# A gather queue in a graph network: the wait for landed rows moved to the start of each second chunk

**Profile.** How to read it: one execution, slowest core, us unless ns; L and a number is a source line. 1 busy time by engine, 2 the same in 40 slices (tenths; PEclk the granted TensorE clock), 3 DMA queues, 4 the chain that set the end, 5 groups by cost and what they waited for, 6 DMA issues and landing times.

```text
span 9061.0 us, 146989 instructions
## 1 busy us (share of the span) xinstructions
PE 5687.2 (63%) x23750; PEld 3991.2 (44%) x23751; DVE 3034.2 (33%) x7227; ACT 1223.9 (14%) x2511; POOL 6351.5 (70%) x6737
## 2 busy tenths in 40 slices
PE   4666636667787777867787677854455444544555
PEld 2444425634454444534454444533444344433444
DVE  3444474522333223422333233432223122332222
ACT  2111106611121111211111111100000000000000
POOL 3666646467776777767776777757776777767776
PEclk8567759889998899988998888865555555555556
DMA  6888845333333333333333333322222222212222
GB/s 168 247 245 254 245 146 150 104 104 102 107 109 96 103 103 108 108 94 103 107 107 96 104 103 104 105 57 53 56 56 53 53 54 54 57 49 53 54 58 53
DMA packets 948141, 946.65 MB, mean 104 GB/s; under 512 B 414507, under 2 KB 681958, under 8 KB 947556
## 3 DMA queue, kind: packets, MB, share of 16 engines
q0 software_dynamic: 213248, 462.82, 18.7%
q1 hardware_dynamic: 627032, 393.23, 16.1%
q10 hardware_dynamic: 107788, 89.93, 3.0%
HBM read 799.72 MB, written 152.12 MB: 105 GB/s over the span
## 4 chain that ended last, share of the span: by engine, by line
POOL 34%; issue 28%; DMA 24%; PE 8%; DVE 3%; SPq 1%; POOLq 1%; DVEq 0%; ACT 0%; ACTq 0%
POOL rows L784 31%; DMA rows<-node_rows,idx 16%; DMA sums<-kv_rows,idx 6%; PE ps_big L1014 3%; POOL sums L784 3%; PE ps_seg L935 2%; DMA rows<-value_rows_by_edge 1%; POOLq L352 1%; PE ps_big L935 1%; DMA kv_rows<-gate 1%; PE ps_mm L959 0%; POOL rows L809 0%; PE ps_t L1002 0%; SPq L510 0%; PE ps_t L947 0%
## 5 line engine op out<-in xcount | busy, mean ns | idle before, releaser
L784 POOL DMA_INDIRECT rows<-node_rows,idx x5488 | 5323.6, 970 | 1912.8 <-issue 1474.4
L1525 DVE SCALAR_TENSOR_TENSOR onehots<-iota_f,win_base,dst_ch 128x512 f32<-128x512 f32 x1722 | 1296.2, 753 | 4948.7 <-PE ps_seg L935 4752.5
L935 PE MATMUL ps_seg<-rows,onehots 128*128 x6864 | 1533.6, 398 | 1698.4 <-POOLq L775 1503.9
L935 PEld LDWEIGHTS ps_seg<-rows,onehots 128*128 128x128 f32 x6864 | 1341.8, 292 | 1882.8 <-issue 1877.7
L1014 PE MATMUL ps_big<-q_res,ident 128*128 (+1 forms) x1960 | 1158.6, 676 | 841.0 <-POOLq L775 809.8
L935 PEld LDWEIGHTS ps_seg<-onehots 128*128 128x128 f32 x7840 | 1134.8, 209 | 742.1 <-issue 520.4
L935 PE MATMUL ps_seg<-onehots 128*128 128x128 f32 x7840 | 1128.9, 291 | 186.5 <-DVE sums L1545 186.5
L1014 PE MATMUL ps_big<-rows,ident 128*128 (+1 forms) x1960 | 1131.5, 662 | 0.0
L1233 ACT ACTIVATE onehots<-ps_big 128x512 f32<-128x512 f32 x980 | 584.9, 597 | 3348.4 <-PE ps_big L1014 3348.4
L784 POOL DMA_INDIRECT sums<-kv_rows,idx x784 | 763.9, 974 | 354.0 <-issue 221.7
L1014 PEld LDWEIGHTS ps_big<-q_res,ident 128*128 128x128 f32 x1960 | 323.3, 206 | 933.3 <-issue 926.2
(11 more groups left out here) (205 smaller groups left out, 2526.7 us busy)
## 6 DMA issues: line engine op xcount, KB each, us to landing
q_res<-gates_by_edge SPq DMA_DIRECT2D x784, 256.0 KB
rows<-node_rows,idx POOLq DMA_INDIRECT x5488
rows<-dst_padded SPq DMA_DIRECT2D x196, 256.0 KB, 4.6
value_rows_by_edge<-sums SPq DMA_DIRECT2D x196, 256.0 KB, 3.1
gates_by_edge<-gate ACTq DMA_DIRECT2D x196, 256.0 KB
rows<-value_rows_by_edge SPq DMA_DIRECT2D x196, 256.0 KB, 3.2
node_rows<-h_res ACTq DMA_DIRECT2D x49, 448.0 KB
sums<-kv_rows,idx POOLq DMA_INDIRECT x784
```

The source lines that it names most:

```text
L784: pool.indirect_dma_start(target[:, r, j, :], None, table, bass.IndirectOffsetOnAxis(ap=idx[:, half, r, j:j + 1], axis=0)).then_inc(rows_l ...
L935: last = nc.tensor.matmul(banks[u % len(banks)][:, 0:width], onehots[:, u, j, :], rhs(j), start=j == 0, stop=j == J - 1)
L1525: V.scalar_tensor_tensor(onehots[:, u, :, :], of_window_.rearrange("p (a n) -> p a n", a=1).to_broadcast([P, J, P]), win_base[:, ds(w, 1)] ...
```

**Timings so far.**

- median of three runs: 9072.02 us (9068.2 to 9080.81)
- profiled execution: 9062.8 us, span 9061.0 us
- GpSimd busy: 6351.5 us (70%)
- TensorE matmuls busy: 5687.2 us (63%)
- VectorE busy: 3034.2 us (33%)
- GpSimd in one stretch of an edge layer, 4000 to 5000 us: 734.71 us busy, 756 instructions, DMA 38%
- GpSimd in one stretch of a convolution, 7000 to 8000 us: 747.34 us busy, 767 instructions, DMA 21%
- first pass, 400 to 800 us: GpSimd 272.77 us busy, DMA 85%
- TensorE's summing matmuls (L935) waiting for L775, 5850 us to the end: 1503.9 us, 539 times

**Reference program.**

```python
# attention layer (first pass gathers k and v rows by src)
score = einsum('ehd,ehd->eh', q[dst], k[src]) * rel_pri / SQRT_DK
m = v[src] * softmax_by_dst(score)[:, :, None]
t = segment_sum(m, dst)
# four layers with edge gates
for l in range(4):
    msg = relu(x[src] + ea)
    agg = segment_sum(msg, dst)
    ...
# two graph convolutions and a linear graph layer
out = segment_sum(h[src] * norm[:, None], col)
```

**Modification.** At chunks with an even place in the loop (the first of a pass left out), GpSimd tells of the chunk before ahead of its first gather, and so ahead of the wait for a free slot. At odd chunks the telling stays between the third and the fourth gather. The number of gathers, of tellings and their amounts is the same.

```diff
                     if r == 0:
                         pool.wait_ge(idx_loaded[half], (pairs_before + pair + 1) * 16)
+                    def tell_before():
+                        tell_rows((r - 1) % RING, turn if r >= 1 else turn - 1)
+
+                    pair_begins = n % 2 == 0
+                    if pair_begins and not is_first(c):
+                        tell_before()
                     wait_alone(pool, "pool", slot_free, before * RING + c + 1)
                     for j in range(J):
                         pool.indirect_dma_start(
                             target[:, r, j, :], None, table,
                             bass.IndirectOffsetOnAxis(ap=idx[:, half, r, j:j + 1], axis=0)).then_inc(rows_landed[r], 16)
-                        if j == J - 2 and not is_first(c):
-                            tell_rows((r - 1) % RING, turn if r >= 1 else turn - 1)
+                        if j == J - 2 and not pair_begins:
+                            tell_before()
```

**After the run.** Slower: a run takes 21.2% more time than it did.

The changed kernel takes 10995.89 us (median of 8 runs, 10981.24 to 11006.14) against 9071.54 us before: 1924 us more, a ratio of 1.2121 (95% interval 1.2108 to 1.2134). The forecast was 11080 us, in 10600 to 11400.

A forecast was written before the change was run, and what follows sets the result against it. The prediction took GpSimd's gathers to bound the kernel. Onto 9071.54 us it added 1325 to 1865 us for node-row passes, leaning upper, and 200 to 350 us for the first pass: 11080 us, range 10600 to 11400.

The forecast's parts named there:

- the path was GpSimd's, and every stop would count: Whole loop: GpSimd's gathers set the pace, TensorE mostly waits for rows, and all the added waiting lies on the end-setting path.
- The price of a stop in a pass of node rows: Seven node-row passes: each drain stretches the 1.25 us between gathers to 3.2 to 4.0; 679 drains cost 1325 to 1865 us.
- a lean to the upper half: Node-row passes: the loss was expected in the upper half of 1325 to 1865 us.
- The first pass, 200 to 350 us: First pass, double rows: landings of 4 to 5 us, some 3 to 4 us per drain, less existing waits: 200 to 350 us.
- telling earlier gives nothing back: Consumers of the rows: they wait for landings, so earlier telling was claimed to return no time.
- The strongest way out: After each drain: eight gathers start without the 0.30 us gap, returning 2.4 us, leaving about 9070 us; within 0.2% given 0.02.

**Why the prediction was right.**

**The main cause.** The change makes GpSimd wait, at every second chunk, until nothing is in flight, and GpSimd's gathers were the pace of the program. In a pass of node rows the gathers follow each other every 1.25 us; after the change GpSimd stands idle for 2.5 us before each eighth one instead of 0.30. There are 679 such stops in seven passes and 97 in the first. Node rows lost 1660 us and the first pass 266, together 1926 of the 1929 us by which the profiled span grew. A kernel with that wait alone, and the telling left in its old place, took 11003.92 us beside 10995.89 with the whole change. A kernel that told at the very places of the change, but of the chunk two back, took 8979.43 us beside 9072 before. So it is the landing in flight that costs, not the place of the wait or the time of the telling.

**That the path was GpSimd's, and every stop would count.** Right. The forecast read this from a gather row whose idle time was nearly all a fixed gap, and from a TensorE that waited for rows. With a stop at every chunk the seven passes lost 3339 us for 1365 stops and with one at every second chunk 1660 us for 679, 2.45 us each in both (2.43 and 2.35 in idle time alone): no ring slot and no consumer took up any of it.

**The price of a stop in a pass of node rows, 1.95 to 2.75 us, with a lean to the upper half.** The forecast added the landing of the last gather (2.47 to 3.24 us) and 0.75 us until the next one starts, and took off the 1.25 us that lie between two gathers anyway. The range held the measured 2.45, but two terms were off against each other, so that the whole forecast came within 84 us is partly luck. The lean rested on the last gather of the program, which landed 3.24 us after its start; the drained gathers landed after 2.45 to 2.5 us in most stops, as those with others behind them do. The step from the landing to the next gather's start was put at 0.75 us, and took 0.95 to 1.0: 0.75 for the issue, as in the one stop of the kernel before that the forecast had read, and the rest for the telling and the slot's wait, which now stand in a row with it. The typical stop therefore costs 2.5 - 0.3 = 2.2 us. What is missing to 2.45, about a quarter of a microsecond each on the mean, is longer stops in the layers with edge gates (2.66 us on the mean, beside 2.49 in the convolutions), somewhat larger gaps behind the stop (0.37 us on the mean), and 66 us of longer gathers (5323.6 to 5389.6 us busy). The wait for the gates, which the telling includes in those layers, is not what makes the stops longer: with a bare wait for the rows in its place they were 2.85 us. The longer gathers aren't tied to the change: with the wait alone the same gathers were busy for 5293.1 us.

The Trainium skill ("DMA: Bandwidth & Descriptors", section "Anatomy of one DMA — SWDGE (gpsimd) path") puts a DMA from GpSimd at about 2.0 us fixed plus bytes over 436e3, most of the fixed part being the confirmation that the last byte has landed. For the 64 KB of one node-row gather that makes 2.15 us, an estimate from that page. The trace shows 2.45 us, 0.3 more, of which GpSimd itself is busy for 0.94; the measured figure is the one used here.

**The first pass, 200 to 350 us.** Right at 266. The forecast took a landing at 4 to 5 us, a stop at 3 to 4 us more than before, and less the waits that were there already. The working was loose: its own landing, with 0.75 to the next start and less the 1.25 between gathers, makes 3.5 to 4.5 us a stop. The stops had a median of 4.3 us and a mean of 4.14, so 3.84 us more than the fixed gap; the landings that they waited for had a median of 4.3 us, and about one in ten took 5.1 us or longer. And 97 us of waits that the kernel before already had at its fourth gathers fell away: its median gap there went from 0.7 to 0.30 us.

**That telling earlier gives nothing back.** Right in the passes of node rows: with the same stops they took 8658 us with the telling moved ahead and 8641 with it left in its old place. Telling one chunk later in the whole program changed little there either (7003 us beside 6998 before). In the first pass the two kernels with the same stops took 1373 and 1408 us; that difference rests on one profile each and was not followed up.

**The strongest way out, that the 0.30 us gap is back pressure of gathers in flight and vanishes after a drain.** It did not happen: the gathers behind a stop keep their 0.30 us (the first of them 0.37 on the mean), also with a stop at every chunk.

**What to carry to other kernels.**

An issuing engine that sets the pace must never wait for its own latest transfer: put the wait behind enough later issues to outlast a landing, and count the price as landing plus restart less the normal pitch (here 3.45 - 1.25 us), times the number of stops. How many issues are enough depends on the load: three gathers of 1.25 us covered node rows, which landed in about 2.5 us, but not always the double rows of the first pass, where telling of the chunk two back removed 95 us of waiting that nobody had put on the account. One gather of cover hid little more than its own length: with one gather left to run at each wait, the stop fell from 2.50 to 1.10 us and the kernel took 10016.37 us. The loss can therefore be estimated by counting the issues that still run while the transfer lands: for node rows that gave 645 us, and their idle time grew by 697.

**What the hardware showed that was not expected.**

- A wait that was met late costs more than its lateness: from the landing to the next gather's start it took about 1.0 us, 0.75 of it after the last wait was met, where gathers that are queued ahead follow each other with 0.30 us.
- In the first pass the stop depends on how many gathers went before it: 4.3 us after eight, 2.8 us after four. The mean load differs little: the DMA engines were busy 70% of the time from 400 to 1000 us with stops at every second chunk, and 64% with stops at every chunk. But the other transfers' packets in the traces come in bursts. In the 2.5 us behind the start of the eighth gather they kept the DMA engines 63% busy, behind that of the fourth, in the same kernel, 24%, and with stops at every chunk 14%; the gathers landed after medians of 4.3, 2.9 and 2.8 us. So the longer landing goes along with the traffic of the other transfers; a longer backlog of gathers goes along with it too, and neither was varied alone.
- The last gather of the program landed 3.24 us after its start in the kernel before, where about 2.5 us is usual in the middle of a pass. It is not alone: the last gather of each of the seven passes of node rows landed after 3.10 to 3.35 us. Of the 512 edges of that chunk 352 are padding, which all take the same row; whether this makes it slower was not tried.
